# A graph network on one core: 30 dense destination tiles in the second layer in place of 32

## The edit

```diff
-DENSE = (32, 32, 34)
+DENSE = (32, 30, 34)
 TD, GATHERED = max(DENSE), min(DENSE)
 TWICE = TD - GATHERED
 TS = TILES - GATHERED
```

## The program it belongs to

```python
def _gcn_conv(x, W, b, src, dst, norm, num_nodes):
    h = x @ W
    msg = h[src] * norm[:, None]
    agg = jax.ops.segment_sum(msg, dst, num_segments=num_nodes)
    return agg + b
...
    h = jax.nn.relu(_gcn_conv(x, W1, b1, src, dst, norm, num_nodes))
    h = jax.nn.relu(_gcn_conv(h, W2, b2, src, dst, norm, num_nodes))
    return _gcn_conv(h, W3, b3, src, dst, norm, num_nodes)
```

## Baseline

| | |
|---|---|
| median of three runs (lowest, highest) | 2425.6 us (2415.5, 2438.09) |
| profiled execution, its own time | 2428.45 us |
| its span | 2426.7 us |
| TensorE matmul, busy | 1969.3 us (81%) |
| GpSimd, busy | 1131.4 us (47%) |
| VectorE, busy | 1029.9 us (42%) |
| ScalarE, busy | 527.7 us (22%) |
| indirect gathers of rows, all layers | 947, 937.6 us busy |
| mean granted clock of TensorE | 0.895 |

### Profiler output for the unedited kernel

The page is one execution under the profiler, slowest core; times in us unless marked ns, Lnnn a source line. Parts: engine busy times, 40 slices in busy tenths (PEclk is TensorE's granted clock), DMA queues, the critical chain, the costliest instruction groups (busy, mean ns, idle before and its releaser), DMA issues. The chain is left out here.

```text
span 2426.7 us, 28656 instructions
## 1 busy us (share of the span) xinstructions
PE 1969.3 (81%) x10097; PEld 1095.5 (45%) x10097; DVE 1029.9 (42%) x3205; ACT 527.7 (22%) x1126; POOL 1131.4 (47%) x1217
## 2 busy tenths in 40 slices
PE   6776688779787788987888888888999978755998
PEld 5553355445444445533444334443434433323566
DVE  6679576666454445522111111110534344454222
ACT  5613133233333334401111111110000000000210
POOL 4303626446554545323666555642566656513011
PEclk8856799889998989999999889999999989886999
DMA  6237424334444445464655555543677767564000
GB/s 230 82 107 265 162 97 150 124 128 141 159 142 151 140 142 181 173 220 159 218 181 195 176 178 181 196 167 135 235 264 259 253 215 246 191 196 135 12 18 25
DMA packets 166994, 402.11 MB, mean 166 GB/s; under 512 B 28651, under 2 KB 118945, under 8 KB 154056
## 3 DMA queue, kind: packets, MB, share of 16 engines
q1 hardware_dynamic: 109976, 255.74, 29.8%
q0 software_dynamic: 50592, 138.13, 18.4%
q10 hardware_dynamic: 6288, 6.42, 0.8%
HBM read 284.18 MB, written 116.01 MB: 165 GB/s over the span
## 5 line engine op out<-in xcount | busy, mean ns | idle before, releaser
L1436 POOL DMA_INDIRECT space_rows<-row_dram,src_s x947 | 937.6, 990 | 558.5 <-PE ag L958 217.7
L946 PE MATMUL ag<-space_a,space_ring 128*128 128x512 f16 x2107 | 657.6, 396 | 11.0 <-POOL space_ring L1444 7.6
L914 PE MATMUL pw<-space_tables 128*128 128x147 f16 (+1 forms) x2022 | 344.7, 255 | 127.4 <-ACT space_ring L1190 49.9
L914 PEld LDWEIGHTS pw<-space_tables 128*128 128x128 f16 x2022 | 222.6, 118 | 340.0 <-DVE space_tables L714 77.9
L958 PE MATMUL ag<-space_rows,hots 128*128 128x512 f16 x947 | 367.8, 388 | 4.2 <-issue 3.9
L1190 ACT ACTIVATE space_ring<-pw 128x784 f16<-128x784 f32 (+1 forms) x257 | 219.5, 858 | 390.4 <-PE pw L914 299.4
L714 DVE TENSOR_TENSOR space_tables<-iota_two,space_tables 128x294 f16<-128x294 f16 (+1 forms) x1011 | 301.2, 330 | 0.0
L711 DVE TENSOR_TENSOR space_tables<-iota_many,space_tables 128x512 f16<-128x512 f16 x506 | 212.5, 420 | 151.1 <-PE pw L914 121.6
L946 PEld LDWEIGHTS ag<-space_a,space_ring 128*128 128x128 f16 x2107 | 205.8, 101 | 119.3 <-issue 18.1
L946 PE MATMUL pw<-space_b,space_ring 128*128 128x512 f16 x784 | 213.2, 394 | 8.3 <-DVE space_work L738 8.3
L946 PE MATMUL pw<-space_a,space_ring 128*128 128x512 f16 x686 | 181.3, 393 | 6.8 <-issue 6.6
(11 more groups left out here) (350 smaller groups left out, 1916.6 us busy)
## 6 DMA issues: line engine op xcount, KB each, us to landing
space_ring<-adj SPq DMA_DIRECT2D x49, 1568.0 KB
adj<-space_ring SPq DMA_DIRECT2D x34, 1568.0 KB
space_tables<-adj SPq DMA_DIRECT2D x17, 1568.0 KB
space_work<-extra SPq DMA_DIRECT2D x147, 128.0 KB
space_rows<-row_dram,src_s POOLq DMA_INDIRECT x947
extra<-hots SPq DMA_DIRECT2D x2, 6272.0 KB, 31.6
space_b<-in_x_turned SPq DMA_DIRECT2D x7, 896.0 KB, 12.6
space_a<-in_x SPq DMA_DIRECT2D x7, 896.0 KB, 5.2
```

The lines of the kernel that those rows point to most:

```text
L914: pe.matmul(pw[v % 2][:, half, at_c:at_c + n], olo[:, j % RING // 2, :, j % 2 * 2 + i], ohi[:, j % RING, 0:n, i], start=s == FIRST[w], sto ...
L946: mm = pe.matmul(bank(q), a[:, k, :], hh[l][:, k, :], start=i == 0 and not own, stop=i == TILES - 1)
L1436: pool.indirect_dma_start(slots[g % GR], None, row_dram[STEP_LAYER[g]], bass.IndirectOffsetOnAxis(src_s[:, s:s + 1], 0)).then_inc(g_in[g % ...
```

## Measured

New time over old: 1.0204, so slower.

The changed kernel took 2481.2 us (median of 10 runs, 2463.01 to 2503.06) against 2434.33 us (10 runs, 2415.5 to 2457.14) for the kernel before: a ratio of 1.0204, 95% interval 1.0154 to 1.0253. The forecast was 2414 us. The profiled execution spans 2479.9 us, against 2426.7 us before.

What follows compares the result with a forecast made beforehand. It took TensorE's matmuls to bound layer two: 52 fewer at 0.215 us gain 11 us, up to 17 with stalls and half clock, with 1 us taken off for small tables and short waits; forecast 2414 us, 2396 to 2436 in 8 of 10.

Steps and rivals of the forecast that it cites:

- The first step: Layer two of three: TensorE's matmuls set the pace; the change makes them 52 fewer, 98 out and 46 in.
- the chain of sums: Layer two: the 69.1 us of waits ahead of transposes hang on sums of 49 tiles, which the change leaves.
- The saving of 11 us: TensorE in layer two: 52 fewer matmuls at 0.215 us each save 11 us, perhaps 17 with stalls and half clock.
- The added 44 gathers "fit": GpSimd in layer two: 374 gathers at 1.25 us need 468 us, 55 more, within a stretch shrinking from 520 to 505.
- The added rows: Gathers of layer two: 5.6 MB more of rows are read, and no engine waits long for them.
- GpSimd's 107.4 us of waits as slack: GpSimd in the stretch of gathers: 107.4 us waiting for TensorE to free slots leave room for the added 55 us.
- The strongest way to the other side: Layer two: slots run empty, TensorE waits, its clock falls; 25 us later, 2450 us; slower by over 1% had chance 0.10.

## Looking back

### Why the prediction was wrong

The main cause of the slowdown: GpSimd's gathers, not TensorE's matmuls, set the pace of the second layer, before and after. From the first matmul of one gathered tile to that of the next it takes about 30 us (30.5 before, 30.0 after), while TensorE alone needs 21.0 us for the same work, as measured with the gathers of that layer left out of the changed kernel. The change adds two gathered tiles, so about 60 us; the others became 0.5 us cheaper each, and the layer grew by 49.5 us, from 606.6 to 656.1 us. With the gathers of the layer left out the changed kernel took 0.9516 of the time before, with every second one 0.9499, with all 1.0204.

*The first step, that TensorE's matmuls set the pace where the change acts,* is the one that failed. I read it from its busy time, from its idle time standing ahead of transposes (69.1 us, which I put down to the chain of sums), and from GpSimd waiting 107.4 us for TensorE to free slots. With the gathers left out that idle time, 77.4 us in the changed kernel, shrank to 11.9 us in the stretch of gathered tiles: it hung on the gathers. The mirror of the change shows that it is not so: with 34 dense tiles in the layer, 53 matmuls more and 43 gathers less than before, the kernel took 2382.7 us, a ratio of 0.9806. The Trainium skill warns of the first sign (Trainium Kernel Development and Optimization, section Performance Expectations): matmul busy time is "a bad metric for how close a kernel is to roofline, because matmuls are pipelined", and the share of weight loads is a good one. The trace agrees: in the stretch of gathered tiles matmuls look busy for 410.0 of 491 us before (84%), weight loads for 202.9 us (41%), and without gathers the same column shows 192.0 of 379 us (51%).

*The saving of 11 us for 52 matmuls at 0.215 us* was right as TensorE's work, but it lay beside the path: TensorE had time over, 30 us for a tile that it can do in 21.0.

*The added 44 gathers "fit", 468 us of issue into a stretch of 505 us.* The issue time was right, 1.25 us each. The stretch was not TensorE's own length: the gathers themselves had made it so long, and between the first and the last of its tiles it did not shrink but grew from 487.4 to 539.9 us. Without gathers TensorE goes from the first to the last of the 19 tiles in 378.1 us, where 358 gathers need 358 x 1.25 = 448 us of issue. With 32 dense tiles the two were about level: 392 us for 314 gathers, and some 389 us for 1787 matmuls at TensorE's own pace (an estimate, 378.1 x 1787 / 1736). So I should have set GpSimd's issue time against TensorE's pace at full clock, not against the measured length: there was no room for more. (The added rows are 44 x 128 x 1024 bytes, 5.8 MB and not 5.6; nothing hangs on that.)

*GpSimd's 107.4 us of waits as slack* failed with it. They are part of the same round, as the rows at the end of a tile show: a burst of gathers fills the slots, the sum behind the tile starts late (9.2 us after its last gathered matmul), TensorE stands 7.28 us at the transpose and goes on at half clock, and GpSimd finds no slot. They came back in the changed kernel (103.1 us) on top of the added issue. So the layer moves on by one gather in about 1.5 us and not in 1.25: 1.56 before, 1.51 after, 1.59 with 34 dense tiles.

*The strongest way to the other side* had the gathers fall behind, TensorE wait and its clock fall, and so much came: the granted clock of the stretch went from 0.92 to 0.88. But it saw this come through slots that run empty, at 25 us and as the less likely case. The rows do not show empty slots: in the changed kernel the gather of each step had ended at least 6.1 us before its matmul is listed. The sums and the freed slots came late, and the layer paid 49.5 us.

It is the number of gathers and not their bytes: with half of each row fetched the ratio stayed at 1.0162. That fits what the Trainium skill says of such rows (Perfetto Trace Analysis, section DMA Instruction — SWDGE (GPSIMD)): the end that the profiler shows is the end of writing descriptors, not of moving data. The trace agrees, with 944 ns for half a row against 949 ns.

Open: why the layer needs 1.5 us for each gather where the issue needs 1.25. It is not the issue time alone, for with 34 dense tiles 271 gathers need 339 us of issue, TensorE some 395 us (an estimate by the pace above), and the stretch still took 432 us. Half as many signals from TensorE did not change it (ratio 1.0233), nor did half the bytes. That sums and slots are released late is shown by the rows; what delays them is not.

### What to carry to other kernels

Where two engines feed each other through slots, waits on both sides do not tell which has time over. Take the rate of each engine in a stretch where it runs unbroken (here 21.0 us of TensorE for a tile against 358 / 18 gathers of 1.25 us, 24.9 us) and compare those, not the busy time with a length that the slower one has made. This tells which one falls behind, but it is a lower bound: together they took 30.0 us for a tile. And a balance of this kind is quickly found by a run with the mirror of the change, or with the suspected supply left out.

### What the runs showed of the hardware that was not expected

While GpSimd issued gathers without a gap, the profile listed the last gathered matmul of a tile well ahead of the moment when VectorE and GpSimd could go on behind it: 1425.10 against 1434.29 us, though GpSimd had ended the gather of that step 11.1 us before the matmul. With every second gather left out the distance was 0.42 us, and the granted clock, 0.88 with all of them, was 1.00 over the stretch. The rows do not tell whether the matmuls are listed too early or their signals came late. Idle time of TensorE in such a stretch is put down to the next instruction with a wait, here the transpose whose sum was late, and not to the gathers whose load brings the delay.
